# Reordering the loads, stores and drain of an attention and quantised FFN kernel

## The chip, the cores and the metric

One core of a Trainium2 chip runs the whole program. The metric is the device time of one execution in microseconds (us), as a median over several executions. Five engines work side by side, each through its own instruction list in order: PE (TensorE), DVE (VectorE), ACT (ScalarE), POOL (GpSimd) and SP (SyncE), which here only issues DMAs. They wait for each other by semaphores.

## The reference

32 sequences of 64 tokens, width 256, 32 heads of 8, context width 128, FFN width 1024. The inputs come as two blocks of work:

```python
def xattn(x, ctx, pos, Wq, Wkv, Wout, bout):
    q = rope(x @ Wq, pos); k, v = split(ctx @ Wkv); k = rope(k, pos)
    w = softmax(einsum('bqhd,bkhd->bhqk', q, k) / sqrt(8))
    return einsum('bhqk,bkhd->bqhd', w, v) @ Wout + bout
def ffn(x, W1, b1, W2, b2, s1, s2):            # fq: round to s, clip to 4 bits
    h = fq(x, s1) @ fq(W1).T + fq(b1)          # weight scale = max|W| / 7
    return fq(relu(h), s2) @ fq(W2).T + fq(b2)
x = x + xattn(layernorm(x), ctx, pos, ...)
x = x + ffn(layernorm(x), ...)
```

## The kernel before

**Tiles and steps.** The 2048 tokens are 16 tiles of 128 (two sequences each), 8 chunks of 2 tiles and 4 wide blocks of 512. A first stage (to about 58 us) projects queries and keys, rotates them, splits each into a high and a low half in float16, and writes both halves to scratch in HBM (`q_scr`, `k_scr`; `store_queries(n)`, `store_keys(n, c)` for wide block n). SP loads them back, laid out by head: for each chunk "max" loads (`load_max_k`, `load_max_q`: high halves only, for the row maxima) and "main" loads (`load_main_k`, `load_main_q`: all halves, for the exact logits). Buffers are double, by the parity b of the chunk.

**The attention stage** is written as steps (it, j), with it from 0 to 3 and j from 0 to 3; step number s = 4 it + j. A step works on tile s for the maxima, tile s-1 for the transposition of the maxima, s-2 for the logits and exponentials, s-3 for the product with the values, s-4 for the output projection. On PE a step is, in order: `max_logits` group 0, `attend` half 0, `max_transpose`, `logits` group 0, `max_logits` 1, `logits` 1, `max_logits` 2, `attend` half 1, `logits` 2, `out_project`, `max_logits` 3, and then `o_transposes` and `logits` 3. ACT does four pairs of exponential (L700) and float16 high part (L712), a copy of the maxima row (L626) and `oT_copy` (L720). POOL does four low parts (L522) and one bias add (L528). DVE does four maxima reductions (L965), the division (L1009, L1017), the residual add (L1028) and row statistics (L817). `attend` half 1 waits for the fourth low part of its tile. At the end of a DVE step `weights(s)` puts in the work for the FFN: rounding of weights in steps 4 to 7, quantised biases in steps 8 to 10, the variance of tiles 0 to 7 in step 11, their scale factors in step 13.

**SP's list** (`loads(it)`, `extras(p)`) is written by hand. Each `max_row` waits for ACT's copy of the maxima of one tile, so what stands behind it in the list waits too. `extras` puts the stores of wide blocks 2 and 3 in between.

**The drain** (from about 149 us) finishes the last three tiles while the FFN's first block starts: `normalised(n)`, `quantised(n)` make its 4-bit input on DVE, `xq_transposes(n)` and `ffn1(n, f)` follow on PE, `hidden` turns an `ffn1` bank into activations (on ACT, or on DVE for the f in `BY_VECTOR` of block 0), `clip_hidden` clips them in pairs on DVE, and `ffn2(n, i)` is the second product, 8 matmuls over f. `PARTS2` cuts the 16 tiles into the parts whose variance and power (`rstd2` on POOL, L544) are computed together; `add_constant` (L554) is POOL's add ahead of the last add.

## Time and profile before

| what | us |
|---|---|
| median of 3 runs (lowest, highest) | 208.26 (208.0, 210.82) |
| the profiled execution | 206.16 |
| its span on the core | 204.4 |
| busy: PE, DVE, ACT, POOL | 165.4, 162.6, 152.2, 146.9 |
| mean granted PE clock, as a share of full speed | 0.933 |

The page's 40 slices are 5.1 us each. PE is 9 tenths busy or so in most slices between 81 and 158 us. Its clock stands at half in slices 12 to 15 (61 to 82 us) and at full speed otherwise but for parts of a slice. The DMA engines are nearly full until about 102 us and almost idle from 155 us on. No engine is busy all the time: the kernel's time is made by waits of the engines for each other. Times in the timeline are microseconds from the start of the span; a bracket at the end of a row says how long the engine was idle before it and what it waited for.

### The profile page before, as it was taken

The numbers are of one execution on the slowest core, as the hardware profiler recorded it, in microseconds if no ns is written. First come the engines' busy times: TensorE is split into PE (matmuls) and PEld (weight loads), VectorE is DVE, ScalarE is ACT, GpSimd is POOL, SyncE is SP. The second block draws the span as 40 slices with busy tenths as digits, with TensorE's granted clock in tenths as the row PEclk, the third lists the DMA queues.
The fourth block names the chain that finished last, engine by engine and source line by source line (L and its number), as shares of the span: only waits on it lengthen the run. The fifth ranks groups of instructions, "written<-read, shape, count | busy, mean of one in ns | idle before, by whom it ended". The sixth has DMA issues, their size and how long they took to land.

```text
span 204.4 us, 5543 instructions
## 1 busy us (share of the span) xinstructions
PE 165.4 (81%) x2082; PEld 111.5 (55%) x2082; DVE 162.6 (80%) x357; ACT 152.2 (74%) x256; POOL 146.9 (72%) x142
## 2 busy tenths in 40 slices
PE   0398989998567779999688899969878677989983
PEld 0154365454256467667565766747656444656562
DVE  1959999997988947898797789889757986999532
ACT  5975888669589746899595787987898856778840
POOL 6174697799889846988688588899789949187000
PEclk9999999999955557999997999999999999999999
DMA  5999999599999779989889397692620000021323
GB/s 94 329 385 368 230 253 252 165 170 193 265 267 274 134 184 222 214 215 196 166 226 174 79 202 146 154 165 79 146 55 8 0 3 0 0 67 39 103 83 126
DMA packets 32030, 32.85 MB, mean 161 GB/s; under 512 B 6284, under 2 KB 28964, under 8 KB 31844
## 3 DMA queue, kind: packets, MB, share of 16 engines
q1 hardware_dynamic: 31584, 32.26, 66.5%
q8 instruction: 17, 0.28, 0.7%
q10 hardware_dynamic: 420, 0.24, 0.4%
q14 instruction: 9, 0.07, 0.2%
HBM read 18.99 MB, written 8.39 MB: 134 GB/s over the span
## 4 chain that ended last, share of the span: by engine, by line
SPq 29%; PE 19%; DVE 16%; DMA 12%; POOL 9%; issue 7%; ACT 6%; ACTq 0%; DVEq 0%
SPq L334 7%; DMA qk<-q_scr 5%; DMA x_sb<-in_x 5%; SPq L323 5%; PE ps L1433 5%; SPq L318 4%; PE ps L1351 3%; SPq L328 3%; PE ps L1421 3%; SPq L297 3%; DVE qk L1081 2%; POOL rot_or_w L467 2%; PE ps L1305 2%; SPq L305 2%; DVE bnst L817 2%
## 5 line engine op out<-in xcount | busy, mean ns | idle before, releaser
L965 DVE TENSOR_REDUCE nmax<-ps 128x8 f32<-128x512 f32 x64 | 42.2, 686 | 8.3 <-PE ps L1246 7.8
L700 ACT ACTIVATE ctx_or_p<-ps 128x512 f32<-128x512 f32 x64 | 37.4, 585 | 14.7 <-PE ps L1305 14.4
L522 POOL TENSOR_TENSOR proj_or_probs<-ctx_or_p,proj_or_probs 128x512 f16<-128x512 f32 x32 | 37.7, 1194 | 10.5 <-ACT proj_or_probs L712 10.3
L522 POOL TENSOR_TENSOR prod_or_out<-ctx_or_p,prod_or_out 128x512 f16<-128x512 f32 x32 | 36.6, 1162 | 7.9 <-ACT prod_or_out L712 7.9
L1246 PE MATMUL ps<-qk,q_st 96*64 96x192 f16 (+2 forms) x416 | 28.5, 254 | 8.8 <-DVE nmax L965 6.3
L1305 PE MATMUL ps<-qk,k_st 97*64 97x192 f16 (+2 forms) x416 | 28.5, 255 | 2.4 <-DMA qk<-q_scr 2.0
L1246 PEld LDWEIGHTS ps<-qk,q_st 96*64 96x64 f16 x416 | 17.7, 121 | 16.9 <-issue 8.1
L467 POOL TENSOR_TENSOR rot_or_w<-prod_or_out 128x512 f32<-128x512 f32 x16 | 21.0, 1331 | 6.8 <-DVE prod_or_out L930 6.6
L763 ACT ACTIVATE trig_or_ffn<-ps,b1u,sc 128x512 bf16<-128x512 f32 x29 | 20.9, 776 | 5.3 <-PE ps L1421 5.3
L1305 PEld LDWEIGHTS ps<-qk,k_st 97*64 97x64 f16 x416 | 16.4, 118 | 8.5 <-issue 4.3
L712 ACT ACTIVATE prod_or_out<-ctx_or_p 128x512 f16<-128x512 f32 x32 | 20.2, 630 | 1.0
L712 ACT ACTIVATE proj_or_probs<-ctx_or_p 128x512 f16<-128x512 f32 x32 | 20.2, 630 | 1.0
L930 DVE TENSOR_TENSOR prod_or_out<-ps,trig_or_ffn 128x512 f32<-128x512 f32 x32 | 19.8, 679 | 0.0
L1351 PE MATMUL ps<-wo,o_buf 128*128 128x256 f32 x64 | 19.4, 429 | 0.0
L1433 PE MATMUL ps<-rot_or_w,trig_or_ffn 128*128 128x256 bf16 x128 | 16.1, 273 | 2.2 <-DVE trig_or_ffn L1112 2.2
L1208 PE MATMUL ps<-ctx_or_p,proj_w_or_b 128*128 128x512 f32 x16 | 9.6, 732 | 8.8 <-DMA proj_w_or_b<-in_wk 8.4
L1433 PEld LDWEIGHTS ps<-rot_or_w,trig_or_ffn 128*128 128x128 bf16 x128 | 12.2, 98 | 7.2 <-DVE trig_or_ffn L1112 3.9
L1217 PE MATMUL ps<-proj_or_probs,proj_w_or_b 128*128 128x512 f32 x32 | 15.2, 603 | 0.0
L1328 PE MATMUL ps<-xln_or_v,proj_or_probs 128*128 128x36 f16 x384 | 12.6, 181 | 3.0 <-POOL proj_or_probs L522 3.0
L1328 PE MATMUL ps<-xln_or_v,prod_or_out 128*128 128x36 f16 x384 | 12.5, 181 | 2.9 <-POOL prod_or_out L522 2.8
L1328 PEld LDWEIGHTS ps<-xln_or_v,prod_or_out 128*128 128x128 f16 x384 | 11.1, 97 | 5.7 <-POOL prod_or_out L522 2.9
L817 DVE BATCH_NORM_STATS2 bnst<-x_sb 128x6 f32<-128x256 f32 x32 | 12.3, 415 | 2.3 <-DMA x_sb<-in_x 2.2
(132 smaller groups left out, 322.2 us busy)
## 6 DMA issues: line engine op xcount, KB each, us to landing
k_scr<-hl_or_h SPq DMA_DIRECT2D x12, 256.0 KB, 4.6
k_st<-k_scr SPq DMA_DIRECT2D x16, 176.0 KB, 3.7
qk<-q_scr SPq DMA_DIRECT2D x32, 88.0 KB, 4.4
xln_or_v<-v_all SPq DMA_DIRECT2D x16, 144.0 KB, 3.8
qk<-in_w SPq DMA_DIRECT2D x4, 512.0 KB, 10.4
out_y<-prod_or_out SPq DMA_DIRECT2D x8, 256.0 KB, 2.1
x_sb<-in_x SPq DMA_DIRECT2D x1, 1536.0 KB, 9.7
qk<-qk SPq DMA_DIRECT2D x1, 1536.0 KB, 14.3
```

The source lines that it names most:

```text
L467: nc.gpsimd.tensor_tensor(rot[w][:, h * WIDE:(h + 1) * WIDE], prod[:, 2 * h, :], prod[:, 2 * h + 1, :], op).then_inc(rot_half, 1)
L522: nc.gpsimd.tensor_tensor(p_lo[ph % 2][:, cols], p32[:, g, :], p_hi[ph % 2][:, cols], ALU.subtract).then_inc(plo_ok, 1)
L700: nc.scalar.activation(p32[:, g, :], ps[:, 2 + g % 2, :], ACT.Exp, scale=SM_SCALE).then_inc(exp_ok, 1)
L712: nc.scalar.activation(p_hi[ph % 2][:, 512 * g:512 * g + 512], p32[:, g, :], ACT.Copy).then_inc(phi_ok, 1)
L763: nc.scalar.activation(hq[n % 2][:, f, :], ps[:, 1 + (FT * n + f) % H_BANKS, :], ACT.Identity, scale=UA[:, 0:1], bias=b1u[:, f:f + 1]).the ...
L930: ins = V.tensor_tensor(prod[:, 2 * h + eo, :], ps[:, 2 + 2 * w + eo, :], cs[:, trg, n * WIDE:(n + 1) * WIDE], ALU.mult)
L965: V.tensor_reduce(nmax[:, ph % 2, HG * g:HG * g + HG], ps[:, g % 2, :].rearrange("p (h k) -> p h k", k=SEQ), AX.X, ALU.max, negate=True).t ...
L1246: ins = T.matmul(ps[64 * s:64 * s + 64, g % 2, cols], q_st[b][0:KROWS, tr, c:c + SEQ], qk[0:KROWS, b, 1, heads, c:c + SEQ], start=True, st ...
L1305: ins = T.matmul(ps[64 * s:64 * s + 64, 2 + g % 2, cols], k_st[b][0:KROWS + 1, tr, c:c + SEQ], qk[0:KROWS + 1, b, 0, heads, c:c + SEQ], st ...
L1328: ins = T.matmul(av_out[:, hp, :], pr[ph % 2][:, hp * P:(hp + 1) * P], vmov[:, ph // 2, ph % 2, part, :, hp * 2 * VC:(hp + 1) * 2 * VC], s ...
L1351: ins = T.matmul(ps[:, 7, 0:DIM], oT[:, e, :, :].rearrange("p s q -> p (s q)"), wo[:, e, :], start=(e == 0), stop=(e == 1))
L1433: ins = T.matmul(out, hq[n % 2][:, f, i * P:(i + 1) * P], w2q[:, f, :], start=(f == 0), stop=(f == FT - 1))
```

## The change

No computation is added or removed; instructions move. On SP, chunk 2's max loads and the six loads of `load_main_q(1, 1)` now stand ahead of the four key stores of wide block 2; those stand behind the next values' load; query stores of blocks 2 and 3 each move later. On PE, `logits` 3 stands ahead of `o_transposes` in a step; in the drain `out_project` of the last tile and its transposition move behind more `ffn1`, and `ffn2(n, 0)` waits for each clipped pair by itself. On DVE the biases take four steps instead of three, the first 8 tiles' variance and power go in two parts of 4 (`PARTS2` has four parts), `normalised(1)` is cut in three pieces of 2, 1 and 1 tiles, the first ahead of `quantised(0)`, and `hidden(0)` takes the place of `hidden(3)`. On POOL a loop is written out, and the powers of 4 tiles stand in steps 11 and 12.

```diff
-    BIAS_STEPS = (8, 9, 10)
-    PARTS2 = ((0, 2 * WT), (2 * WT, 3 * WT), (3 * WT, TILES))
+    BIAS_STEPS = (8, 9, 10, 13)
+    PARTS2 = tuple((n * WT, n * WT + WT) for n in range(NWIDE))
-    BY_VECTOR = (1, 3, 5)
+    BY_VECTOR = (0, 1, 5)
...
# SP, extras(p) and loads(it)
-                if p == 1:
-                    store_keys(2, 0)
-                    store_keys(2, 1)
-                if p == 2:
+                if p == 3:
                     store_queries(2)
-                if p == 3:
+                if p == 5:
                     store_queries(3)
...
                 load_v(p + 2, 1)
+                if it == 0:
+                    store_keys(2, 0)
+                    store_keys(2, 1)
...
                     load_max_q(chunk + 3, 1)
+                    extras(p + 3)
                     load_main_k(chunk + 2, 0)
                     load_main_q(chunk + 2, 0)
-                extras(p + 3)
...
# POOL
+            for it in range(1, TAIL):
+                for j in range(4):
+                    low_part(*lagged(it, j, 2))
+                    add_bias(*lagged(it, j, 2))
+                    if 4 * it + j in (11, 12):
+                        rstd2(4 * it + j - 11)
...
             low_part(TAIL - 1, 3)
-            rstd2(1)
             pool.wait_ge(r2_ok, 1)
             add_constant(0)
+            rstd2(2)
             add_constant(1)
-            rstd2(2)
+            rstd2(3)
...
# DVE, weights(step)
-                if step == 11:
-                    variance_sums(3, *PARTS2[0], TILES + PARTS2[0][1])
-                    variance_scaled(3, *PARTS2[0])
-                    variance_done(3, *PARTS2[0], var2_ok)
-                if step == 13:
-                    norm2_factors(0)
+                if step in (10, 11):
+                    n = step - 10
+                    variance(3 + n, *PARTS2[n], TILES + PARTS2[n][1], var2_ok)
+                if step in (12, 13):
+                    norm2_factors(step - 12)
...
# DVE, biases(part): these two lines go from part 0 to a part of their own
                     V.tensor_scalar(b1i[:, :], b1[:, :], IC12[:, 0:1], -I32, ALU.mult, ALU.max)
                     link(V.tensor_scalar(b2i, b2[:, :], IC12[:, 1:2], -I32, ALU.mult, ALU.max))
...
# ACT, hidden(0) and the last exponentials
-                    if n == 0 and f == 4:
+                    if n == 0 and f == 6:
+                        xqT_copy(1)
+                    if n == 0 and f == 7:
                         oT_copy(TAIL - 1, 3)
...
                     if g == 1:
                         xqT_copy(0)
-                    if g == 2:
                         oT_copy(TAIL - 1, 2)
...
# PE, ffn2(n, i)
-                if i == 0:
-                    pe.wait_ge(h_ok, FT // 2 * (n + 1))
...
+                    if i == 0 and f % 2 == 0:
+                        pe.wait_ge(h_ok, FT // 2 * n + f // 2 + 1)
```

The places that matter, in the rows of the compiled program (before, then after). SP's list behind the first load of values (`load_v(0, 0)`), where `k_scr<-hl_or_h` is a key store of block 2, `qk<-k_scr` and `q_st<-q_scr` are the max loads of chunk 2, `qk<-q_scr` are main loads, `qk<-mrow` is `max_row(0, 2)` and `xln_or_v<-v_all` the next load of values:

```order
L297 DMA k_scr<-hl_or_h 128x4x256 x4
L334 DMA qk<-q_scr 16x2816 x4
L334 DMA qk<-q_scr 16x2560 x2
L318 DMA qk<-k_scr 16x2816 x2
L318 DMA qk<-k_scr 16x2560
L323 DMA q_st<-q_scr 16x2816 x2
L323 DMA q_st<-q_scr 16x2560
L347 DMA qk<-mrow 1x32x128
```

After the change, from the same place on:

```order
L318 DMA qk<-k_scr 16x2816 x2
L318 DMA qk<-k_scr 16x2560
L323 DMA q_st<-q_scr 16x2816 x2
L323 DMA q_st<-q_scr 16x2560
L334 DMA qk<-q_scr 16x2816 x4
L334 DMA qk<-q_scr 16x2560 x2
L347 DMA qk<-mrow 1x32x128
L340 DMA xln_or_v<-v_all 64x4x288 x2
L297 DMA k_scr<-hl_or_h 128x4x256 x4
```

The stores went from the head of this stretch to its end, and the max loads to its head; the wait for the query stores of block 1 stands now between the two max loads. The end of a PE step, from `out_project` (L1351) to `max_logits` 3 (L1246), `o_transposes` (L1340) and `logits` 3 (L1305):

```order
L1351 MATMUL ps<-wo,o_buf 128x256 x2
L1246 MATMUL ps<-qk,q_st 64x192 x4
L1246 MATMUL ps<-qk,q_st 64x128 x2
L1340 MATMUL ps<-ident,o_buf 128x128 x2
L1305 MATMUL ps<-qk,k_st 64x192 x4
L1305 MATMUL ps<-qk,k_st 64x128 x2
```

After the change:

```order
L1348 MATMUL ps<-wo,o_buf 128x256 x2
L1243 MATMUL ps<-qk,q_st 64x192 x4
L1243 MATMUL ps<-qk,q_st 64x128 x2
L1302 MATMUL ps<-qk,k_st 64x192 x4
L1302 MATMUL ps<-qk,k_st 64x128 x2
L1337 MATMUL ps<-ident,o_buf 128x128 x2
```

The last group of logits no longer stands behind the transposition. DVE's list at the start of the drain, from the last row statistics of step 15 (L817) on; L1081 is `normalised`, L1092 and L1094 `quantised`, L1009 and L1017 the division of tile 13:

```order
L817 BN_STATS bnst<-x_sb 128x6
L1092 TENSOR_SCALAR hl_or_h<-hl_or_h 128x1024
L1094 TENSOR_SCALAR hl_or_h<-hl_or_h 128x1024
L1009 RECIPROCAL rden<-ps 128x32
L1017 TENSOR_TENSOR o_buf<-ps,rden 64x16x2x8 x2
L1028 TENSOR_TENSOR x_sb<-ps,x_sb 128x256
L817 BN_STATS bnst<-x_sb 128x6
L1128 TENSOR_TENSOR proj_w_or_b<-ps,proj_w_or_b 128x256
L1081 TENSOR_SCALAR qk<-x_sb,mv,rs 128x256 x4
L1009 RECIPROCAL rden<-ps 128x32
```

And after the change:

```order
L811 BN_STATS bnst<-x_sb 128x6
L1076 TENSOR_SCALAR qk<-x_sb,mv,rs 128x256 x2
L1087 TENSOR_SCALAR hl_or_h<-hl_or_h 128x1024
L1089 TENSOR_SCALAR hl_or_h<-hl_or_h 128x1024
L1004 RECIPROCAL rden<-ps 128x32
L1012 TENSOR_TENSOR o_buf<-ps,rden 64x16x2x8 x2
L1023 TENSOR_TENSOR x_sb<-ps,x_sb 128x256
L811 BN_STATS bnst<-x_sb 128x6
L1076 TENSOR_SCALAR qk<-x_sb,mv,rs 128x256
L1123 TENSOR_TENSOR proj_w_or_b<-ps,proj_w_or_b 128x256
```

Two of the four `normalised(1)` tiles went ahead of `quantised(0)`.

## Rows read from the trace of the kernel before

**Rows 1.** Stretches: busy us (PE, PEld, DVE, ACT, POOL; then PE), PEclk, DMA.

```profile
60.00:80.00 20.00, 16.13 (x238) 12.24 (x234) 14.11 (x22) 14.51 (x26) 15.04 (x14) 0.52 0.88 204
...
110.00:111.00 1.00, 1.00 (x3) 0.50 1.02 144
```

**Rows 2.** Timeline of PE: start, duration, work, idle before it; attention steps.

```profile
79.42 0.41 PE L1246 MATMUL ps<-qk,q_st 96*64 96x192 f16 x6
...
88.95 0.77 PE L1328 MATMUL ps<-xln_or_v,prod_or_out 128*128 128x36 f16 x24 [0.19 <-POOL prod_or_out L522]
...
91.40 0.44 PE L1340 MATMUL ps<-ident,o_buf 128*128 128x128 f32 x2
91.77 0.41 PE L1305 MATMUL ps<-qk,k_st 97*64 97x192 f16 x6
...
94.77 0.77 PE L1328 MATMUL ps<-xln_or_v,proj_or_probs 128*128 128x36 f16 x24 [0.21 <-POOL proj_or_probs L522]
...
148.14 0.41 PE L1246 MATMUL ps<-qk,q_st 96*64 96x192 f16 x6
```

**Rows 3.** Timeline of ACT, last exponential and high part of a step.

```profile
92.22 0.60 ACT L700 ACTIVATE ctx_or_p<-ps 128x512 f32<-128x512 f32 x1 [0.55 <-PE ps L1305]
92.85 0.63 ACT L712 ACTIVATE proj_or_probs<-ctx_or_p 128x512 f16<-128x512 f32 x1
```

**Rows 4.** Timeline of POOL, the low part behind it.

```profile
93.56 1.15 POOL L522 TENSOR_TENSOR proj_or_probs<-ctx_or_p,proj_or_probs 128x512 f16<-128x512 f32 x1 [0.62 <-ACT proj_or_probs L712]
```

**Rows 5.** Timeline of SP's queue (issue times).

```profile
58.48 3.26 SPq L297 DMA_DIRECT2D k_scr<-hl_or_h  x4
...
67.64 2.90 SPq L323 DMA_DIRECT2D q_st<-q_scr  x3
...
81.62 2.26 SPq L305 DMA_DIRECT2D q_scr<-proj_or_probs  x2
...
88.51 1.35 SPq L347 DMA_DIRECT2D qk<-mrow  x1
```

**Rows 6.** Timeline of PE, rows behind long waits in the attention stage.

```profile
72.82 0.64 PE L1246 MATMUL ps<-qk,q_st 96*64 96x192 f16 x6 [2.35 <-issue]
...
100.58 0.41 PE L1305 MATMUL ps<-qk,k_st 97*64 97x192 f16 x6 [1.54 <-DMA qk<-q_scr]
...
103.70 0.41 PE L1246 MATMUL ps<-qk,q_st 96*64 96x192 f16 x6
...
108.31 0.41 PE L1246 MATMUL ps<-qk,q_st 96*64 96x128 f16 x6 [1.57 <-DVE nmax L965]
...
118.10 0.41 PE L1246 MATMUL ps<-qk,q_st 96*64 96x192 f16 x6
...
138.08 0.76 PE L1328 MATMUL ps<-xln_or_v,prod_or_out 128*128 128x36 f16 x24 [1.19 <-POOL prod_or_out L522]
```

**Rows 7.** Timeline of DVE: the bias piece in step 8, `normalised` in the drain.

```profile
106.27 1.26 DVE L905 TENSOR_SCALAR proj_w_or_b<-b,sc 128x256 f32<-128x256 f32 x1
...
157.00 3.96 DVE L1081 TENSOR_SCALAR qk<-x_sb,mv,rs 128x256 f32<-128x256 f32 x4
...
174.65 1.38 DVE L1081 TENSOR_SCALAR hl_or_h<-x_sb,mv,rs 128x256 f32<-128x256 f32 x4
```

**Rows 8.** Groups of instructions by form, POOL: count, busy us, mean ns.

```profile
L544 POOL TENSOR_TENSOR rstd<-ve,mhalf 128x4 f32<-128x4 f32 x2 | 2.3, 1138 | 6.3 <-DVE ve L841 6.3
...
L544 POOL TENSOR_TENSOR rstd<-ve,mhalf 128x8 f32<-128x8 f32 x1 | 1.7, 1654 | 0.0
```

**Rows 9.** Timeline of PE in the drain and at the FFN's second products.

```profile
162.18 0.44 PE L1340 MATMUL ps<-ident,o_buf 128*128 128x128 f32 x2 [1.77 <-DVE o_buf L1017]
...
169.54 0.44 PE L1340 MATMUL ps<-ident,o_buf 128*128 128x128 f32 x2 [2.24 <-DVE o_buf L1017]
...
174.06 1.05 PE L1433 MATMUL ps<-rot_or_w,trig_or_ffn 128*128 128x256 bf16 x8 [0.61 <-DVE trig_or_ffn L1112]
...
197.27 3.67 PE L1433 MATMUL ps<-rot_or_w,trig_or_ffn 128*128 128x256 bf16 x32 [0.70 <-DVE trig_or_ffn L1112]
```

More of the change, by code:

```diff
@@ L534, in _ @@
                 add_bias(0, j)
-            with pool.Fori(1, TAIL - 1) as it:
-                for j in range(4):
-                    low_part(*lagged(it, j, 2))
-                    add_bias(*lagged(it, j, 2))
             def rstd2(part):
@@ L555, in add_constant @@
                 ins.then_inc(xc_ok, 1)
-            for j in range(4):
-                low_part(*lagged(TAIL - 1, j, 2))
-                add_bias(*lagged(TAIL - 1, j, 2))
-                if j == 0:
-                    rstd2(0)
+            for it in range(1, TAIL):
[4 more added lines that the diff above has]
+                        rstd2(4 * it + j - 11)
             low_part(TAIL - 1, 2)
@@ L903, in biases @@
                     link(V.reciprocal(IC12, C12))
+                elif part == 1:
                     V.tensor_scalar(b1i[:, :], b1[:, :], IC12[:, 0:1], -I32, ALU.mult, ALU.max)
                     link(V.tensor_scalar(b2i, b2[:, :], IC12[:, 1:2], -I32, ALU.mult, ALU.max))
-                elif part == 1:
+                elif part == 2:
                     V.tensor_scalar(b1i[:, :], b1i[:, :], I32, ROUND, ALU.min, ALU.add)
@@ L1073, in norm2_factors, with normalised @@
                 ins.then_inc(rs_ok, 1)
-            def normalised(n):
-                dve.wait_ge(rs_ok, n)
-                dve.wait_ge(xqb_ok, n - 1)
-                for i in range(WT):
+            def normalised(n, tiles=range(WT)):
+                dve.wait_ge(rs_ok, n + 1)
+                if n > 1:
+                    dve.wait_ge(xqb_ok, n - 1)
+                for i in tiles:
                     tl = n * WT + i
@@ L1140, in _ @@
             last = TAIL - 1
+            normalised(1, (0, 1))
             quantised(0)
@@ L1144, in _ @@
             moments(last, 0)
+            normalised(1, (2,))
             constant_row()
-            normalised(1)
+            normalised(1, (3,))
             normalise(last, 2)
@@ L1150, in _ @@
             constant_scaled()
+            hidden(0)
             quantised(1)
@@ L1154, in _ @@
             moments(last, 2)
-            variance(4, *PARTS2[1], TILES + PARTS2[1][1], var2_ok)
-            clip_hidden(0, (0,))
-            hidden(3)
             normalise(last, 3)
             hidden(5)
-            clip_hidden(0, (2, 4, 6))
-            norm2_factors(1)
+            clip_hidden(0, (0, 2))
+            variance(5, *PARTS2[2], TILES + PARTS2[2][1], var2_ok)
+            clip_hidden(0, (4, 6))
+            norm2_factors(2)
             norm2(2)
@@ L1164, in _ @@
             moments(last, 3)
-            variance(5, *PARTS2[2], 2 * TILES, var2_ok)
+            variance(6, *PARTS2[3], 2 * TILES, var2_ok)
             clip_hidden(1, (0, 2))
             finish(0, 0)
-            norm2_factors(2)
+            norm2_factors(3)
             clip_hidden(1, (4, 6))
@@ L1464, in _ @@
             ffn1(0, 2)
+            ffn1(0, 3)
             attend(last, 3, 1)
-            ffn1(0, 3)
             ffn1(0, 4)
-            o_transposes(last, 3)
             ffn1(0, 5)
@@ L1471, in _ @@
             ffn1(0, 6)
-            out_project(last, 3)
             ffn1(0, 7)
+            o_transposes(last, 3)
             for n in range(NWIDE):
@@ L1477, in _ @@
                         ffn1(n + 1, f)
+                    if (n, f) == (0, 1):
+                        out_project(last, 3)
                     if f % 2:
```

15 lines of the change are left out of this document (6 added, 9 removed).

## The prediction, made before the changed kernel had run

> **What bounds the kernel now.** I read the page's slices first, then the timeline of PE for its waits, then ACT, POOL, DVE and SP at the places of those waits. No engine is full: each stretch is bound by a loop of waits, so every term below is a wait or a piece of such a loop.
>
> In the attention stage an undisturbed step takes 5.82 us, from one `attend` half 1 at 88.95 to the next at 94.77 [rows 2]. That wait ends with POOL's fourth low part, which starts at 93.56 and lasts 1.15; POOL had been idle for 0.62 waiting for ACT [rows 4], and ACT for 0.55 waiting for PE's fourth logits before its 0.60 and 0.63 [rows 3]. Those logits start at 91.77, right behind the transposition that starts at 91.40 [rows 2]. So the loop is: low part, `attend` 1, `logits` 2, `out_project`, `max_logits` 3, `o_transposes`, `logits` 3, exponential, high part, low part. All else has some air.
>
> From the `max_logits` 3 at 79.42 to that at 148.14 are 11 steps in 68.72 us [rows 2]; 11 times 5.82 is 64.0, so 4.7 us are disturbances. I see three [rows 6]: 1.54 for main loads (100.58), 1.57 for DVE's maxima (108.31), 1.19 for POOL (138.08). The second is the dear one: the two steps from 103.70 to 118.10 take 14.40 instead of 11.64, since PE's clock stood at 0.50 (1.2 GHz) at 110 to 111 us [rows 1], right behind that idle stretch. Before 79 us there is the wait of 2.35 ahead of 72.82 [rows 6], with the clock at 0.52 on the mean of 60 to 80 us [rows 1]. In the drain PE waits 1.77 and 2.24 for DVE's division and then 0.61 ahead of the first `ffn2`; the last of the four such waits is 0.70 [rows 9].
>
> **The change, part by part**, against the profiled execution's 206.16 us (span 204.4). The median shown is 208.26, 2.10 above it; I take the difference over to the median.
>
> *Max loads ahead of stores.* SP issued chunk 2's query max loads at 67.64 and needed 2.90 for them, to 70.54, behind four key stores of 3.26 [rows 5]; PE's wait ended at 72.82 [rows 6]. Now they are issued from about 58.5 on. The query one waits for block 1's query stores, issued a few us ahead; even 5 us more leaves them ahead of 70.5. PE loses nothing there: -2.35. Bounds: 0, if another load takes its place, and -2.35. What is queued behind that wait, the main queries of chunk 1 and the maxima row, was itself behind the stores before, so it is not later.
>
> *Logits 3 ahead of the transposition.* The loop loses 91.77 - 91.40 = 0.37 [rows 2]. POOL has 0.62 to give [rows 4], ACT 0.55 [rows 3]; PE has 0.21 at this wait [rows 2] and small gaps elsewhere. Bounds -0.21 and -0.37 a step; I take -0.35, as two engines allow more than the 0.37: 11 steps, -3.9. ACT's copy of the transposed tile stands behind the fourth high part in any case, 1.23 of work that covers the later transposition.
>
> *Biases over four steps.* The piece of 1.26 [rows 7] leaves step 8 for step 9. Step 8 and its slow clock cost 14.40 - 11.64 = 2.76 [rows 6]. The piece then costs step 9 between nothing and 1.26; DVE's work in step 8 was longer than this by the small pieces that stay there, so I take 0.6. Net -2.1.
>
> *Variance and powers in two parts.* POOL did 8 tiles at once in 1.65; 4 tiles take 1.14 [rows 8], so two are 2.28 and no saving. With the shorter step POOL has 0.62 - 0.35 = 0.27 air, so each costs 0.87, together 1.74, where PE lost 1.19 before [rows 6]. DVE gets a second set of small variance operations and a third set of factors: between 0 and 1.5, I take 0.8. Net +1.3. What it buys is that tiles 4 to 7 are ready when the drain begins.
>
> *Loads of the main parts.* SP's `max_row` at 88.51 [rows 5] is followed by three max, three key and six query loads, and PE has the last of them at 100.58 [rows 6], 12.07 later. PE walks that way in two steps and a little (11.64 + 0.3); with steps of 5.47 it arrives 0.7 earlier and waits that much more, at three changes of chunk. The query stores (2.26 at 81.62 [rows 5]) leave the place ahead of this chain, but come back behind it and ahead of the next one. And chunk 2's main loads still stand behind four key stores and two query stores. I take +1.8, from bounds of 0 and 3.5 (2.35 and 1.54 coming back once each is 3.9).
>
> *The drain.* Four `normalised` tiles in 3.96 [rows 7] stood ahead of the division that PE waited 1.77 for [rows 9]. Now two of them fill DVE's idle time ahead of `quantised(0)`, the other two end before `attend` of that tile is done: -1.77. The second wait, 2.24, had the variance and `hidden(3)` ahead of the division; both are behind it now, and PE has four more `ffn1` to do meanwhile. But ACT copies block 1's transposition ahead of tile 15's, so `out_project(15)` comes just as late in its order: of 2.24 and 0.61 I keep 0.8. Together -2.6, bounds -1.0 and -4.6.
>
> *Waits of `ffn2` by pairs.* Only 2 of 8 matmuls (1.05 [rows 9]) stay behind the last pair's wait, so up to 0.79 of each wait is covered: three more waits, the last 0.70 [rows 9]. I take -1.3 for the three, bounds 0 and -2.1.
>
> What is left (POOL's written out loop, ACT's order of copies) I cost at nothing: POOL's calculation of addresses lies inside its idle 0.62 [rows 4].
>
> A page speaks against part of this. DVE's `normalised` took 3.96 for four while POOL worked, and 1.38 for four while POOL was idle [rows 7]: 0.99 against 0.35 each. The Trainium skill (SBUF — State Buffer, "SBUF: two separate sides") says that DVE and GpSimd share a port pair, which whoever starts first holds for the whole instruction while the other is blocked. By that rule, and the trace agrees, small DVE pieces put into a step are paid for in POOL instructions rather than in their own length. My sum has it for the pieces whose length was measured beside POOL.
>
> Sum: -2.35 - 3.9 - 2.1 + 1.3 + 1.8 - 2.6 - 1.3 = -9.15. The profiled execution would take 197.0, the median **199.1 us**.
>
> **Rivals**, on the scale of the median.
> - *SP's list caps the stage* (0.17). The same DMAs remain in one queue, whose long issues (2.90 for three loads, 3.26 for four stores [rows 5]) show that it was full. Then the first term is 0 (the wait moves to chunk 2's main loads) and half of the step term is waited away: 199.1 + 2.35 + 1.95 = 203.4. For it: the wait of 1.54 for main loads [rows 6]. Against: chunk 1's and the maxima's loads are no longer behind stores.
> - *DVE's pieces wait for POOL* (0.18). Each moved piece that was short because POOL happened to be idle costs 0.99 - 0.35 = 0.64 more; steps 10, 12 and 13 have such pieces, and the four `normalised(2)` tiles now lie beside `add_constant`. Five such, 3.2: 202.3. This is the rule of the page just named, applied to every piece.
> - *The clock comes back early* (0.13). Without the wait of 2.35, PE may be granted full clock before 79 us. Of 16.13 busy at 0.52 [rows 1] at most half, 8, would go, and SP's loads hold PE back from using most of it; I take 2.5: 196.6.
> - *The clock stays low, slower than before* (0.05). The drops follow waits on PE, and waits for main loads grow by the fifth term. If one of them, in the steps at about 85 to 96 us, keeps PE at half clock for most of the stage: some 2.6 steps lie between 60 and 80 us [rows 1] (an estimate), which is 1.0 a step more than 5.82 when the wait of 2.35 is taken off; doubling all PE work of a step would be 5.6 more. I take 2. Five slow steps eat the gain, seven decide for slower, eight give 199.1 + 16 = 215.
>
> **How the numbers follow.** The forecast has 0.45 (own range 196.9 to 201.3), the rivals 0.53, the rest is unnamed. Between 195.6 and 205.4 I leave out the slow clock, the far end of the early clock and the ends of several terms together, about 2 in 10. Over 2% is about what a measurement of this kernel can tell from no change: 204.1 and 212.4 are the borders. Faster takes the forecast, the early clock, the port rival and most of the first; a third of that one, and bounds of several terms adding up, go to the same: 0.80, 0.14, 0.06.
>
> **What would show it.** Max loads issued at about 58 to 61 us and no wait over 0.5 at the first group of step 4; steps of 5.4 to 5.5 with the fourth exponential waiting less than 0.3; no wait over 0.7 in step 8 and no half clock behind it; two powers of 1.1 in the attention stage; waits for main loads at the first logits of steps 6, 8, 10 or 12 of 0.5 to 1.5; the first `ffn2` 25.9 - 2.6 = 23.3 us after the last `max_logits` 3 (174.06 - 148.14 = 25.9 before [rows 2, 9]); waits ahead of `ffn2` spread over its pairs. The forecast is wrong if steps stay at 5.8 (another loop is as long), or if PE's clock is low in more stretches than before.

## The result, and the profile after

| | before | after |
|---|---|---|
| median, us (lowest, highest; 4 runs each) | 208.13 (207.32, 210.82) | 214.2 (211.49, 217.26) |
| profiled execution, its span | 206.16, 204.4 | 211.49, 209.7 |
| mean granted PE clock | 0.933 | 0.900 |

The ratio is 1.021, with a 95% interval of 1.011 to 1.031: slower by about 2% (1 to 3%), where 199.1 us was forecast. (Here and below a ratio is taken over the undisturbed executions alone, here two of the four after the change, so it is not that of the medians.)

The page after: busy time of PE and DVE, PE's clock in 40 slices of 5.2 us, and the group of PE's `max_logits`, with its idle time behind the second bar.

```profile
PE 170.6 (81%) x2077; PEld 115.1 (55%) x2082; DVE 170.3 (81%) x365; ACT 153.5 (73%) x256; POOL 149.8 (71%) x143
...
PEclk9999999999755699669889979769699999999999
...
L1243 PE MATMUL ps<-qk,q_st 96*64 96x192 f16 (+2 forms) x416 | 30.2, 265 | 13.0 <-DVE nmax L960 9.9
```

DVE is busy 7.7 us more than before (162.6), with eight more instructions, which at the 0.15 to 0.3 us that the small ones take alone explain 2 us of it at most. PE waits 9.9 us for DVE's maxima. The clock, which before was low in one long stretch and one short one, now dips in six. Stretches of 20 us, columns as in [rows 1]:

```profile
60.00:80.00 20.00, 17.41 (x320) 13.37 (x317) 17.24 (x28) 17.49 (x33) 18.00 (x16) 0.70 0.95 214
...
120.00:140.00 20.00, 15.05 (x232) 10.76 (x233) 15.96 (x37) 11.04 (x22) 12.85 (x14) 0.75 0.60 114
```

The first is better than before (0.52 [rows 1]); the second was at full clock before (1.00). Timeline of PE after, for comparison with [rows 2, 6, 9]:

```profile
75.96 0.41 PE L1243 MATMUL ps<-qk,q_st 96*64 96x192 f16 x6
...
81.57 0.41 PE L1243 MATMUL ps<-qk,q_st 96*64 96x192 f16 x6
...
85.70 0.57 PE L1302 MATMUL ps<-qk,k_st 97*64 97x192 f16 x6 [1.97 <-DMA qk<-q_scr]
...
110.66 0.41 PE L1243 MATMUL ps<-qk,q_st 96*64 96x192 f16 x6
...
116.29 0.41 PE L1243 MATMUL ps<-qk,q_st 96*64 96x192 f16 x6
...
123.19 0.51 PE L1243 MATMUL ps<-qk,q_st 96*64 96x128 f16 x6 [3.93 <-DVE nmax L960]
...
131.66 0.41 PE L1243 MATMUL ps<-qk,q_st 96*64 96x128 f16 x6 [1.77 <-DVE nmax L960]
...
146.39 0.41 PE L1243 MATMUL ps<-qk,q_st 96*64 96x128 f16 x6 [1.56 <-DVE nmax L960]
...
155.65 0.41 PE L1243 MATMUL ps<-qk,q_st 96*64 96x192 f16 x6
...
179.50 1.04 PE L1430 MATMUL ps<-rot_or_w,trig_or_ffn 128*128 128x256 bf16 x8
```

The time of a step is counted from its own fourth `max_logits` to that of the next step, so 110.66 to 116.29 is step 9. The fourth `max_logits` of step 4 comes at 75.96 instead of 79.42: the early loads did their work, 3.46 us of it. An undisturbed step (step 9) takes 5.63 instead of 5.82. By the mark of step 8 the 3.46 us are gone again (104.77 against 103.70): step 5 takes 9.32 and step 7 7.93, with waits at the first logits, of which the 1.97 at 85.70 is for main loads. From there to the mark of step 15 it is 50.88 us instead of 44.44, and what is lost there is lost in steps 10 to 13. By the same marks they take 10.64, 7.62, 7.31 and 8.17 us, together 33.74, where four steps of 5.63 are 22.5 and the kernel before took 24.2 (5.81, 5.83, 5.81, 6.77). What DVE does ahead of the first of these waits, the variance of tiles 0 to 3:

```profile
117.47 0.20 DVE L968 COPY nmax_h<-nmax 128x33 f32<-128x33 f32 x1
117.58 0.42 DVE L811 BATCH_NORM_STATS2 bnst<-x_sb 128x6 f32<-128x256 f32 x1
...
118.37 1.11 DVE L818 TENSOR_TENSOR mv<-bnst 128x4 f32<-128x4 f32 x1
119.40 0.15 DVE L819 TENSOR_TENSOR mv<-bnst 128x4 f32<-128x4 f32 x1
119.48 0.69 DVE L820 SCALAR_TENSOR_TENSOR ve<-bnst 128x4 f32<-128x4 f32 x1
120.20 1.14 DVE L827 TENSOR_TENSOR mv<-mv 128x4 f32<-128x4 f32 x1
121.27 0.16 DVE L828 TENSOR_SCALAR mv<-mv 128x4 f32<-128x4 f32 x1
121.34 0.16 DVE L829 TENSOR_SCALAR ve<-ve 128x4 f32<-128x4 f32 x1
121.53 0.99 DVE L835 SCALAR_TENSOR_TENSOR ve<-mv,ve 128x4 f32<-128x4 f32 x1
122.45 1.98 DVE L960 TENSOR_REDUCE nmax<-ps 128x8 f32<-128x512 f32 x3
```

and POOL beside it, which works from 115.84 on with a pause of only 0.19:

```profile
115.84 2.27 POOL L521 TENSOR_TENSOR proj_or_probs<-ctx_or_p,proj_or_probs 128x512 f16<-128x512 f32 x2
118.30 1.16 POOL L521 TENSOR_TENSOR proj_or_probs<-ctx_or_p,proj_or_probs 128x512 f16<-128x512 f32 x1 [0.19 <-ACT proj_or_probs L707]
119.42 0.73 POOL L527 TENSOR_TENSOR x_sb<-x_sb,bout 128x256 f32<-128x256 f32 x1
120.18 2.33 POOL L521 TENSOR_TENSOR prod_or_out<-ctx_or_p,prod_or_out 128x512 f16<-128x512 f32 x2
```

Seven operations on four numbers per partition take 4.15 us. Each of the four long ones ends where an instruction of POOL ends (119.46, 120.15, and the row of two from 120.18 at 122.51 and, half-way, at about 121.34). Before the change the same seven, on eight numbers, took 0.90 us, while POOL paused for 0.61. First and last of the seven before, on DVE, and then POOL's row:

```profile
125.66 0.17 DVE L824 TENSOR_TENSOR mv<-bnst 128x8 f32<-128x8 f32 x1
...
126.39 0.17 DVE L841 SCALAR_TENSOR_TENSOR ve<-mv,ve 128x8 f32<-128x8 f32 x1
```

```profile
126.41 1.17 POOL L522 TENSOR_TENSOR prod_or_out<-ctx_or_p,prod_or_out 128x512 f16<-128x512 f32 x1 [0.61 <-ACT prod_or_out L712]
```

Three theories. **1**: small DVE operations beside POOL wait out its instructions, PE starves, and the clock falls behind it. **2**: the late main loads (the wait of 1.97 at 85.70) and the clock behind them. **3**: the swap in PE's step is what moves POOL's fourth low part onto DVE's small operations; alone it would be harmless.

### The profile page after: what moved, and what is told of

It reads as the page before. It is cut to its first block, busy times and chain, and to the rows that moved or that the text cites. A ratio compares the mean times of both kernels' runs of the same rounds, so it can differ in the third digit from the quotient of the medians.

```text
span 209.7 us, 5503 instructions
## 1 busy us (share of the span) xinstructions
PE 170.6 (81%) x2077; PEld 115.1 (55%) x2082; DVE 170.3 (81%) x365; ACT 153.5 (73%) x256; POOL 149.8 (71%) x143
## 4 chain that ended last, share of the span: by engine, by line
PE 33%; DVE 27%; SPq 15%; DMA 11%; issue 6%; POOL 5%; ACT 2%; ACTq 0%; DVEq 0%
PE ps L1348 8%; PE ps L1325 6%; PE ps L1302 5%; PE ps L1243 5%; DMA x_sb<-in_x 5%; PE ps L1430 4%; DVE bnst L811 3%; SPq L318 3%; SPq L334 3%; SPq L297 3%; DVE nmax L960 3%; POOL rot_or_w L466 2%; DMA q_st<-q_scr 2%; DMA q_scr<-hl_or_h 2%; PE ps L1418 2%
## 5 line engine op out<-in xcount | busy, mean ns | idle before, releaser
L521 POOL TENSOR_TENSOR proj_or_probs<-ctx_or_p,proj_or_probs 128x512 f16<-128x512 f32 x32 | 38.2, 1207 | 13.8 <-ACT proj_or_probs L707 13.6
L521 POOL TENSOR_TENSOR prod_or_out<-ctx_or_p,prod_or_out 128x512 f16<-128x512 f32 x32 | 39.0, 1226 | 8.7 <-ACT prod_or_out L707 8.4
L1243 PE MATMUL ps<-qk,q_st 96*64 96x192 f16 (+2 forms) x416 | 30.2, 265 | 13.0 <-DVE nmax L960 9.9
L1302 PE MATMUL ps<-qk,k_st 97*64 97x192 f16 (+2 forms) x416 | 29.7, 264 | 4.7 <-issue 2.8
L1302 PEld LDWEIGHTS ps<-qk,k_st 97*64 97x64 f16 x416 | 17.8, 124 | 8.3 <-issue 4.2
L1348 PE MATMUL ps<-wo,o_buf 128*128 128x256 f32 x64 | 22.1, 476 | 0.0
L1348 PEld LDWEIGHTS ps<-wo,o_buf 128*128 128x128 f32 x64 | 13.0, 224 | 4.3 <-issue 0.8
L1012 DVE TENSOR_TENSOR o_buf<-ps,rden 64x256 f32<-64x256 f32 x32 | 13.5, 422 | 0.8
```

Source lines behind the costliest of these rows:

```text
L521: nc.gpsimd.tensor_tensor(p_lo[ph % 2][:, cols], p32[:, g, :], p_hi[ph % 2][:, cols], ALU.subtract).then_inc(plo_ok, 1)
L1243: ins = T.matmul(ps[64 * s:64 * s + 64, g % 2, cols], q_st[b][0:KROWS, tr, c:c + SEQ], qk[0:KROWS, b, 1, heads, c:c + SEQ], start=True, st ...
L1302: ins = T.matmul(ps[64 * s:64 * s + 64, 2 + g % 2, cols], k_st[b][0:KROWS + 1, tr, c:c + SEQ], qk[0:KROWS + 1, b, 0, heads, c:c + SEQ], st ...
L1348: ins = T.matmul(ps[:, 7, 0:DIM], oT[:, e, :, :].rearrange("p s q -> p (s q)"), wo[:, e, :], start=(e == 0), stop=(e == 1))
```

## The experiments

Ratios are to the kernel before, run on the same chip in turn with each kernel, with 95% intervals. Those of parts_only and best_noswap rest on two executions each, the others on three to nine. "Stretch 8-15" is the time from the fourth `max_logits` of step 8 to that of step 15 in the profile.

### One part of the change at a time

**one_part**: the changed kernel with tiles 0 to 7 in one part again.

```
-    PARTS2 = tuple((n * WT, n * WT + WT) for n in range(NWIDE))
+    PARTS2 = ((0, 2 * WT), (2 * WT, 3 * WT), (3 * WT, TILES))
...
-                if step in (10, 11):
+                if step == 11:
```

> The changed kernel, with the variance and the powers of the feed-forward part's tiles 0 to 7 put back into one part (variance in step 11, its factors in step 13); the order of SyncE, the swap in PE's step, the spread biases and the new drain stay. Theory 1 (the split pieces on DVE each wait out an instruction of POOL and starve PE): steps 10 to 14 took 33.74 us in the changed kernel where four plain steps take 22.5; the whole excess of 11 goes except for one short stall of about 1, so the time is about 204 (201 to 207) and the seven small operations ahead of the powers take about 1 us together. Theory 2 (the late main loads of steps 5 and 7 set the result): no more than 1 to 2 us come back, 212 to 214. Theory 3 (the swap has moved POOL's low part onto the place where DVE does its small operations, so one part meets it as well): seven small operations still take 3 to 4 us in step 11, with one stall of some 3 us and a stretch of half clock behind it, about 209.

**swap_only**: the kernel before with

```
                 max_logits(it, j, 3)
+                exponents(3)
                 if a:
                     o_transposes(*a)
-                exponents(3)
```

> The kernel before, with the fourth logits ahead of the transposition of the output in PE's step and nothing else. By theory 1 the swap is innocent: 12 steps at 0.2 us less each, 206 (205 to 207.5), and the small operations of step 11 take 0.9 us as before. By theory 3 it moves POOL's low part onto DVE's small operations of step 11: they take 3 to 4 us, PE idles some 3 us in step 11 or 12, half clock follows, and the time is 209 to 212.

**loads_only**: the kernel before with all edits of the diff to SyncE's list, and no other.

```
-                if p == 1:
-                    store_keys(2, 0)
-                    store_keys(2, 1)
...
+            load_max_k(2, 0)
+            sp.wait_ge(queries_ok[1], QUERY_STORES)
+            load_max_q(2, 0)
             sp.wait_ge(zeros_ok, 6)
             load_main_q(1, 1)
```

> The kernel before, with only SyncE's order changed (loads for the maxima ahead of the stores, the main loads of a pair behind the third store). The first maxima of step 4 come 3.5 us earlier, as in the changed kernel. Theory 2 (late main loads cost more than that): PE waits about 2 us for a DMA in step 5 and again in step 7, each followed by half clock; the excess of these two steps is 6.0 in the changed kernel against 3.1 before, so 208.1 - 3.5 + 2.9 = 207.5 or above. Theory 1 alone (the late loads are a small matter): 204.6 to 206.

**split_only**: the kernel before with the parts and the biases of the diff.

```
-    BIAS_STEPS = (8, 9, 10)
-    PARTS2 = ((0, 2 * WT), (2 * WT, 3 * WT), (3 * WT, TILES))
+    BIAS_STEPS = (8, 9, 10, 13)
+    PARTS2 = tuple((n * WT, n * WT + WT) for n in range(NWIDE))
```

> The kernel before, with only the variance, powers and factors of tiles 0 to 7 in two parts (steps 10 to 13) and the biases over four steps; SyncE's order, PE's step and the drain as before. Theory 1: seven small operations in each of steps 10 and 11 wait out POOL's instructions whatever PE's order is, so steps 10 to 14 lose most of the 9.5 us that the changed kernel loses there: 215 to 218. Theory 3: without the swap they fall into POOL's idle gap, 208 to 210, and no small operation takes over 0.3 us apart from the one or two that did before.

| kernel | ratio | 95% | forecast |
|---|---|---|---|
| one_part | 1.010 | 1.000 to 1.020 | about 0.98 by theory 1, 1.00 by 3, 1.02 to 1.03 by 2 |
| swap_only | 1.022 | 1.012 to 1.032 | 0.99 by theory 1, 1.00 to 1.02 by 3 |
| loads_only | 1.000 | 0.987 to 1.013 | 0.98 to 0.99 by 1, 1.00 by 2 |
| split_only | 1.032 | 1.022 to 1.043 | 1.03 to 1.05 by 1, 1.00 by 3 |

Swap and split each make the kernel slower alone, so neither theory 1 nor 3 is right without the other: the swap takes the pause away from operations that were there, and the split puts operations where there is no pause. In split_only that is step 13 (10.47 us, with a wait of 2.92 for DVE's maxima); the seven operations of its steps 10 and 11 take 1.69 and 0.86 us. one_part missed the forecast of theory 1 for both reasons: the last bias piece of step 13 and the factors, which it keeps, are 1.01, 0.77 and 1.11 us long in it, with a wait of 2.75 behind them, and the seven operations of step 11 take 2.48 us under the swap, with a wait of 1.66. In swap_only the unchanged seven operations of step 11 meet POOL and take 3.3 us together; the two longest are

```profile
126.89 1.07 DVE L833 TENSOR_TENSOR mv<-mv 128x8 f32<-128x8 f32 x1
...
128.68 1.14 DVE L841 SCALAR_TENSOR_TENSOR ve<-mv,ve 128x8 f32<-128x8 f32 x1
```

and PE's timeline in it has

```profile
130.48 0.41 PE L1246 MATMUL ps<-qk,q_st 96*64 96x128 f16 x6 [2.75 <-DVE nmax L965]
```

Step 11 takes 9.40 us in swap_only instead of 5.83. Its step 5 takes 9.59, with a wait of 2.16 ahead of the first logits; before it went without one, so part of what the swap costs in this trace is not DVE's.

In loads_only the wait of 2.35 [rows 6] is gone and the step from 83.78 to 93.53 takes 9.75 with this in it (the row's 0.64 for six matmuls is half clock, 0.41 is full):

```profile
88.28 0.64 PE L1304 MATMUL ps<-qk,k_st 97*64 97x192 f16 x6 [2.33 <-DMA qk<-q_scr]
```

What the maxima's loads gave, the main loads of the next chunk took. Theory 2 is right about this edit, but with a sum of nothing it doesn't make the kernel slower. From the mark of step 4 to that of step 8 the traces of all kernels of this document with the new order of SP take 27.1 to 29.6 us, and those with the old one 23.5 to 28.0, so a single trace says little of the size.

### With the small operations taken out

**few**, **few_swap**, **few_all**: the biases in step 3, and of each variance in the loop only the last operation left; on the kernel before, on the same with the swap, and on the changed kernel.

```
-                if step in BIAS_STEPS:
-                    biases(BIAS_STEPS.index(step))
+                if step == 3:
+                    for part in range(3):
+                        biases(part)
...
-                    variance_sums(3, *PARTS2[0], TILES + PARTS2[0][1])
-                    variance_scaled(3, *PARTS2[0])
-                    variance_done(3, *PARTS2[0], var2_ok)
+                    last_op_alone(*PARTS2[0])
```

> The kernel before, with DVE's small operations between two SBUF buffers taken out of steps 7 to 12 as far as may be: the biases are computed in step 3, and of the seven operations of the variance of tiles 0 to 7 in step 11 six are left out (so the normalisation of these tiles is not the reference's). Control for the next kernel. In the kernel before these operations cost one stall (1.57 us of PE in step 8, with a step of 7.93): 205.5 to 208 by any theory.

> As the control (few), plus the swap in PE's step (fourth logits ahead of the output's transposition). Theory 3 (the swap hurts only by pushing POOL's fourth low part onto DVE's small operations): with hardly any of them left it gains what it gained in the undisturbed steps, 12 times 0.3 to 0.4 us against the control, so 201.5 to 204, and steps 8 to 12 are 5.3 to 5.6 us each. Rival (the swap hurts by itself, by the half clock or by DMA waits): still 2% above its control, 208 to 212.

> The whole changed kernel (SyncE's order, swap, new drain), with the biases in step 3 and six of the seven operations of each of the two variances of steps 10 and 11 left out (so the normalisation of these tiles is not the reference's). Theory 1 and 3: the excess of 11 us of steps 10 to 14 falls to 1 or 2, which gives 202 to 205, below the kernel before. Theory 2 (late main loads and the clock): 210 to 214.

**drain_only**: the kernel before with all of the diff that concerns DVE's, ScalarE's and PE's order behind the loop, `BY_VECTOR`, and the waits of `ffn2` by pairs; POOL's loop is written out in it too, with the powers behind the loop in their new places.

```
-    BY_VECTOR = (1, 3, 5)
+    BY_VECTOR = (0, 1, 5)
...
+            normalised(1, (0, 1))
             quantised(0)
...
+                    if i == 0 and f % 2 == 0:
+                        pe.wait_ge(h_ok, FT // 2 * n + f // 2 + 1)
```

> The kernel before, with only the new order of the drain (DVE's, ScalarE's and PE's, the hidden layer's waits by pairs); the loop's steps as before. From the last maxima to the first product of the second ffn layer it takes 2.1 us less, as in the changed kernel (23.85 against 25.92), and the stretch behind it stays at 26.8: 206 (205 to 207.5). If the drain's gain was only the other side of the later loop: no change, 208.

| kernel | ratio | 95% | stretch 8-15, us |
|---|---|---|---|
| before, changed | | | 44.44, 50.88 |
| few | 1.014 | 1.002 to 1.025 | 46.01 |
| few_swap | 0.991 | 0.978 to 1.004 | 40.96 |
| few_all | 0.999 | 0.985 to 1.012 | 40.30 |
| drain_only | 0.988 | 0.973 to 1.002 | 49.76 |

With the small operations in place the swap costs 2.2%; with hardly any it gains 0.991 / 1.014 = 2.2%, and its undisturbed steps take 5.33 to 5.43. That is theory 3. The stretches alone would not show it: drain_only has the steps of the kernel before and took 49.76 there in its traced execution, the longest of its six, 5.3 us more. All three forecasts in us were missed to the slow side. As a control "few" (205.5 to 208) was poor: in step 3 the biases meet POOL too (1.11 and 0.65 us for two products of one or two numbers), and its stretch has a DMA wait of 2.33 in step 9. few_swap (201.5 to 204) has its biases there too. In few_all (202 to 205) PE waits 4.89 for DVE's maxima at 78.42, and step 7 takes 9.88, with a wait of 2.46 ahead of the first logits. But behind that its stretch is 10.6 us shorter than that of the changed kernel, twice what drain_only and the kernel before differ by.

### The same operations at another place

**moved**: the kernel before with the seven operations of step 11 half a step later.

```
-                if step == 11:
-                    variance_sums(3, *PARTS2[0], TILES + PARTS2[0][1])
-                    variance_scaled(3, *PARTS2[0])
-                    variance_done(3, *PARTS2[0], var2_ok)
...
                 reduces(it, j, (0, 1, 2))
+                if 4 * it + j == 12:
+                    variance(3, *PARTS2[0], TILES + PARTS2[0][1], var2_ok)
                 if n:
                     normalise(*n)
```

> The kernel before, with the same seven small operations of the variance of tiles 0 to 7 done half a step later: in step 12 between DVE's third reduction and the normalisation, where POOL is in the middle of three low parts in a row, instead of at the end of step 11, where it waits 0.6 us for ScalarE. Nothing else differs, neither amount nor order of anything else. Theory 1: each operation waits out an instruction of POOL, 3 to 6 us for the seven, PE idles 2 to 4 us and runs at half clock behind it: 211 to 215. Rival (small operations cost the same anywhere, what hurts in the changed kernel is something else): they take 0.9 us and the time stays at 208 to 209.

Ratio 1.021 (1.012 to 1.029), as expected, and as much as the whole change costs. DVE's timeline:

```profile
130.38 0.39 DVE L824 TENSOR_TENSOR mv<-bnst 128x8 f32<-128x8 f32 x1
...
130.78 1.14 DVE L826 SCALAR_TENSOR_TENSOR ve<-bnst 128x8 f32<-128x8 f32 x1
131.95 1.07 DVE L833 TENSOR_TENSOR mv<-mv 128x8 f32<-128x8 f32 x1
...
133.01 1.12 DVE L835 TENSOR_SCALAR ve<-ve 128x8 f32<-128x8 f32 x1
134.17 0.17 DVE L841 SCALAR_TENSOR_TENSOR ve<-mv,ve 128x8 f32<-128x8 f32 x1
```

3.96 us for what took 0.90, and PE behind it:

```profile
135.55 0.69 PE L1338 MATMUL ps<-ident,o_buf 128*128 128x128 f32 x2 [2.93 <-DVE o_buf L1017]
```

That step takes 10.07 instead of 5.81: 2.93 of waiting, and 1.3 more in what follows at half clock (0.69 for two transposes that take 0.44). No edit of the change is in this kernel; the place alone does it.

**bias_only** and **bias_12** are the kernel before with the biases over four steps, the last pieces in step 13 (the diff) or 12; **parts_only** has the parts of the diff and the old biases.

```
-    BIAS_STEPS = (8, 9, 10)
+    BIAS_STEPS = (8, 9, 10, 13)
```

> The kernel before with only the biases spread over four steps (8, 9, 10, 13) instead of three. As predicted, this alone gains 2.1 us. Theory 1: the stall of step 8 goes, but the three last pieces in step 13 stand ahead of the factors and beside POOL, where they took 1.27, 1.32, 0.57 and 1.20 us in the kernel with the split: no gain or a loss, 207 to 212.

> The kernel before with the biases spread as in bias_only, but the last three pieces in step 12 in place of 13; one number differs between the two kernels. POOL's powers (1.66 us) stand between its turns 12 and 13, so that in step 13 it does four low parts without a pause, while in step 12 it still pauses 0.45 us for ScalarE. Theory 1: in step 12 the three pieces take 0.7 us together instead of 3.1, the wait of 2.94 us and the half clock behind it go, and what I had predicted for the biases (2.1 us less) may show: ratio 0.985 to 1.005 against 1.038. Rival (spreading the biases costs by itself, wherever the last pieces stand): above 1.02.

> The kernel before with only the variance, powers and factors of tiles 0 to 7 in two parts (steps 10 to 13), biases as before. I had predicted a cost of 1.3 us. Theory 1: with the kernel's own order of PE the variances themselves fall into POOL's pause, save one operation of 1.0 us each; but step 10 now has the last bias pieces and the first variance, and the powers come twice: 2 to 4 us, 210 to 213, less than biases and parts together (1.032).

| kernel | ratio | 95% |
|---|---|---|
| bias_only | 1.038 | 1.031 to 1.045 |
| bias_12 | 1.006 | 0.997 to 1.014 |
| parts_only | 1.008 | 0.999 to 1.017 |

The difference of bias_only and bias_12 is one number in the program, 3% of the time; bias_only is slower than its forecast (207 to 212), by theory 1 too. In parts_only the variance of step 10 is dear as well: the bias pieces ahead of it use up POOL's pause, the seven operations take 3.25 us, and PE waits for the maxima in a step of 9.87:

```profile
123.78 0.49 PE L1241 MATMUL ps<-qk,q_st 96*64 96x128 f16 x6 [3.16 <-DVE nmax L961]
```

In bias_only the powers stand ahead of four low parts in a row, on POOL:

```profile
135.75 1.66 POOL L544 TENSOR_TENSOR rstd<-ve,mhalf 128x8 f32<-128x8 f32 x1
137.37 4.56 POOL L522 TENSOR_TENSOR prod_or_out<-ctx_or_p,prod_or_out 128x512 f16<-128x512 f32 x4
```

so step 13 has no pause, and DVE's last bias pieces and factors pay for it:

```profile
138.90 0.78 DVE L911 TENSOR_SCALAR b1i<-b1i,sc 128x8 f32<-128x8 f32 x1
139.59 1.33 DVE L912 TENSOR_SCALAR proj_w_or_b<-proj_w_or_b 128x256 f32<-128x256 f32 x1
140.95 1.01 DVE L913 TENSOR_SCALAR b1u<-b1i 128x8 f32<-128x8 f32 x1
141.87 0.77 DVE L1069 TENSOR_SCALAR rs<-rstd,sc 128x8 f32<-128x8 f32 x1
142.68 1.07 DVE L1072 SCALAR_TENSOR_TENSOR nmr<-mv,rs 128x8 f32<-128x8 f32 x1
```

PE in bias_only:

```profile
144.40 0.64 PE L1247 MATMUL ps<-qk,q_st 96*64 96x128 f16 x6 [2.94 <-DVE nmax L966]
...
146.37 2.08 PE L1352 MATMUL ps<-wo,o_buf 128*128 128x256 f32 x4
```

That step takes 11.11 where it took 6.77 before: 2.94 of waiting and 1.40 of half clock (the granted clock is 0.50 from 144.4 to 148.4, and the output product takes 2.08 instead of 1.13). In bias_12 the same three pieces, in step 12, are

```profile
135.38 0.29 DVE L911 TENSOR_SCALAR b1i<-b1i,sc 128x8 f32<-128x8 f32 x1
135.58 0.28 DVE L912 TENSOR_SCALAR proj_w_or_b<-proj_w_or_b 128x256 f32<-128x256 f32 x1
135.90 0.17 DVE L913 TENSOR_SCALAR b1u<-b1i 128x8 f32<-128x8 f32 x1
```

The effects of the parts (loads, swap, biases, parts of the variance, drain) don't add up: singly 0.0, +2.2, +3.8, +0.8 and -1.2 make +5.6%, the whole is +2.1%. In the changed kernel the step is shifted against POOL, so that of step 13's pieces only two are long (1.12 and 0.77), and PE's wait is 1.56 instead of 2.94.

### The cure

**pool_variance**: the changed kernel with the two variances computed by POOL, ahead of the powers; **best_noswap** and **best_swap**: the kernel before with the new drain, the biases in steps 8 to 11, one part for tiles 0 to 7 with its variance on POOL; without and with the swap.

```
                     if 4 * it + j in (11, 12):
+                        variance_pool(4 * it + j - 11, TILES + WT * (4 * it + j - 10))
                         rstd2(4 * it + j - 11)
```

> The changed kernel, with the two variances of steps 10 and 11 computed by POOL itself, right ahead of the powers, instead of by DVE. Theory 1: DVE has nothing left to wait with in steps 10 and 11, PE's waits of 3.93 and 1.77 us for DVE's maxima and the half clock behind them go; POOL is 1.5 to 2.5 us later in two steps, which PE feels as a wait of up to 1.5 us each time: 206 to 210. Rival (the split is dear whoever does it): steps 10 to 14 still take over 31 us, 212 or more.

> The kernel before with the new drain, the biases spread over steps 8 to 11, and the variance of tiles 0 to 7 (in one part) on POOL. The drain alone gave a ratio of 0.988. Theory 1: the biases' stall in step 8 goes too (2 us with its half clock), while POOL's nine small operations come on top of a step in which it has 0.3 us to spare: ratio 0.975 to 0.99. If moving them to POOL starves PE of low parts: above 0.99.

> The same with the swap in PE's step. Theory 3 (the swap is good by 0.3 to 0.5 us per step wherever DVE has no small operation beside POOL): 0.96 to 0.975, better than both the kernel before and the changed one. If the swap is harmful by itself: above the kernel without it.

**gated_after**: the changed kernel with four waits on POOL, nothing removed; **gated_best**: the kernel before with the new drain, the swap, the biases in steps 8, 9, 10 and 12, one part, and three such waits.

```
                 for g in range(GROUPS):
+                    if gate and g == GROUPS - 1:
+                        pool.wait_ge(*gate)
...
+  gate={10: (var2_ok, 1), 11: (var2_ok, 2), 12: (rs_ok, 1), 13: (rs_ok, 2)}.get(4 * it + j)
```

> The changed kernel with four waits added and nothing taken away: POOL does not begin the fourth low part of its turns 10 to 13 before DVE has done its small operations of that step (the two variances, the factors). Theory 1: these operations then take 0.15 to 0.3 us each in place of up to 1.1, DVE is through in 0.9 us instead of 4.15, PE's waits of 3.93, 1.77 and 1.56 us for the maxima shrink below 1 us, and although every edit of it is a wait the kernel gets faster than the changed one: 206 to 210. Rival (the operations are slow for another reason): the waits only cost, 214 to 217.

> The kernel before with the new drain, the swap, the biases over steps 8, 9, 10 and 12, one part for the tiles 0 to 7, and POOL's fourth low parts of turns 11, 12 and 13 held until DVE has done its small operations. Theory 1: no stall over 1 us in steps 8 to 13 but those for DMA, ratio to the kernel before 0.965 to 0.98, as good as the kernel with the variance on POOL (0.980) or better. Rival: POOL, late by the wait, starves PE of low parts: above 0.985.

| kernel | ratio | 95% |
|---|---|---|
| pool_variance | 1.005 | 1.000 to 1.011 |
| gated_after | 0.997 | 0.991 to 1.003 |
| best_noswap | 0.989 | 0.976 to 1.003 |
| gated_best | 0.993 | 0.986 to 1.000 |
| best_swap | 0.980 | 0.965 to 0.995 |

gated_after settles the case: only waits were added, and the changed kernel went from 1.021 to 0.997 (0.991 to 1.003), level with the one before. First and last of the seven operations of step 10 in it, on DVE, and PE's wait behind them:

```profile
120.08 0.17 DVE L820 TENSOR_TENSOR mv<-bnst 128x4 f32<-128x4 f32 x1
...
120.78 0.16 DVE L837 SCALAR_TENSOR_TENSOR ve<-mv,ve 128x4 f32<-128x4 f32 x1
```

```profile
121.60 0.41 PE L1245 MATMUL ps<-qk,q_st 96*64 96x128 f16 x6 [0.63 <-DVE nmax L962]
```

0.86 us instead of 4.15, 0.63 instead of 3.93; steps 10 to 13 take 25.4 us instead of 33.7. With the variance on POOL (nine instructions, eight of them about 0.20 us, and the powers) the waits of 3.93 and 1.77 go too (pool_variance). But with one part for tiles 0 to 7 POOL spends 3.65 us on it and the powers in one piece, and in best_swap PE has once

```profile
136.60 0.88 PE L1348 MATMUL ps<-xln_or_v,prod_or_out 128*128 128x36 f16 x24 [3.17 <-POOL prod_or_out L523]
```

It has nevertheless the lowest ratio: faster than the kernel before by 2.0% (0.5 to 3.5%), its interval clear of 1, though not by as much as forecast (0.96 to 0.975). Its order against gated_best and best_noswap is open, since their intervals overlap. gated_best missed its forecast (0.965 to 0.98), and 0.993 is where the rival stood (POOL, late by the waits, starves PE). Its trace speaks for another cause: PE waits for POOL no longer than before (1.19 at 140.48), but 2.31 for main loads at 127.89, in a step of 8.89. No run separates the two.

## Why the prediction was wrong

- *Max loads ahead of stores, -2.35*, with *loads of the main parts, +1.8*: the first wait went, 3.46 us by the marks. The second term was **mis-sized**: step 5 alone gave back 3.5 (9.32 after, 5.82 before), and steps 4 to 7 together 4.5 (28.81 after, 24.28 before), over my bound of 3.5. Predicted together -0.55, measured 1.000 (0.987 to 1.013), in which -0.55 lies. The first rival (SyncE's list caps the stage) had this mechanism right; by itself it still left a gain (203.4).
- *Logits 3 ahead of the transposition, -3.9*: **one of the two steps that failed**. The steps did get shorter (5.63, and 5.33 to 5.43 with little else on DVE), but I wrote "POOL has 0.62 to give", and the unchanged variance of step 11 was living in just that pause (125.80 to 126.41). Giving it away for the swap made the seven operations dear. Measured alone +2.2%, about +4.6 us; without small operations -2.2%.
- *Biases over four steps, -2.1*: **the other**. I asked only for step 9, "between nothing and 1.26" (step 9's two pieces took 0.77 us, and PE waited 0.22 there, as said), and put the last three pieces, which went from step 10 to 13, at nothing without a word. Before, the factors took 0.78 and 1.07 in that very step, so the trace showed that it has no pause. Measured alone +3.8%, about +8 us. In step 12 the pieces cost nothing that the measurement shows; the gain of 2.1 did not show there either (1.006). The stall in step 8 was perhaps less than I took it for: with the old biases that step takes 5.91 in loads_only and 6.52 in moved, against 7.93 in the trace that I read.
- *Variance and powers in two parts, +1.3*: measured alone +0.8% (-0.1 to +1.7%), +1.6 us. The number agrees, not the way to it: I charged POOL's powers and 0.8 for DVE's operations, and the cost in the trace is PE's wait of 3.16 behind the seven operations of step 10. Under the swap the same pieces made the waits of 3.93 and 1.77.
- *The drain, -2.6*: from the last `max_logits` 3 to the first `ffn2` 23.85 instead of 25.92, so -2.1. *`ffn2` by pairs, -1.3*: **mis-sized**, 26.78 from there to the end of the last `ffn2` instead of 26.88, so -0.1: the waits ahead of `ffn2` became shorter, and others came (0.74 at 193.26, for DVE's second quantisation). drain_only measured -1.2% (-2.7 to +0.2), against -1.9% for the two terms, and is not clear of nothing.
- *The rivals.* "DVE's pieces wait for POOL" named what happened and was given 0.18 and a price of 0.64 for each of five pieces, from `normalised`, which is longer alone. A piece of 0.16 beside POOL costs up to 0.98 more (1.14), there were some twenty of them and not five, and behind the long waits stood 1.1 to 1.4 us of half clock. My sum used the port rule only where I had read a length beside POOL, and did not ask where each operation would stand against POOL's pauses. "The clock stays low" at 215 came near the number with the wrong cause: the dear steps were 10 to 13, and the waits in them were for DVE, not for loads.

The Trainium skill (SBUF — State Buffer, "SBUF: two separate sides") says that the port pair is locked by "DVE op in a 2-port perf mode, or with two SBUF inputs", and that what comes second fully blocks. The traces agree for the operations with two SBUF inputs (1.14 for four numbers), and for the statistics at 117.58, which have one input and ran at their usual 0.42 while POOL worked from 115.84 to 118.11. Single-input operations of 128x8 were held up as well (1.01, 1.12), and the copy at 117.47, also of one input, was not (0.20); in which mode either ran no trace shows.

## What to carry to other kernels

Where DVE and POOL both work on SBUF, list POOL's pauses and what DVE does in each: a pause looks like slack, and is lost when a step is shortened or a POOL instruction moved into it. Price each small DVE operation by the POOL instruction beside it and not by its own length, and look at what stands behind it in DVE's list: if PE waits for that, PE pays. If they can't be kept apart by order, hold POOL by a semaphore for the 0.9 us that DVE needs: four such waits took the changed kernel from 1.021 to 0.997 here.
